# Gated delta-net block on eight cores: the constant matmuls taken out and the order of all steps rewritten

**Profile.** How to read it: one execution, slowest core, us unless ns; L and a number is a source line. 1 busy time by engine, 2 the same in 40 slices (tenths; PEclk the granted TensorE clock), 3 DMA queues, 4 the chain that set the end, 5 groups by cost and what they waited for, 6 DMA issues and landing times.

```text
span 427.1 us, 9592 instructions; the slowest of 8 cores (412.0 to 427.1 us)
## 1 busy us (share of the span) xinstructions
PE 360.7 (84%) x3287; PEld 278.8 (65%) x3287; DVE 323.6 (76%) x892; ACT 295.9 (69%) x885; POOL 226.2 (53%) x338
## 2 busy tenths in 40 slices
PE   3976775575888998899989997988999986999997
...
DVE  5689999998799865796999799999885342813353
...
POOL 2126648987360688840454389997348882100021
PEclk9999997886999998999999999899999996579999
...
DMA packets 46065, 14.62 MB, mean 34 GB/s; under 512 B 39008, under 2 KB 44448, under 8 KB 46016
## 3 DMA queue, kind: packets, MB, share of 16 engines
...
q10 hardware_dynamic: 720, 0.03, 0.1%
...
## 4 chain that ended last, share of the span: by engine, by line
PE 28%; POOL 27%; DVE 24%; DMA 8%; issue 6%; SPq 5%; ACT 2%; DVEq 0%; POOLq 0%; ACTq 0%
POOL laneA L626 10%; POOL laneT L623 10%; DVE vc L912 5%; DVE KQ L912 5%; PE ring L1409 4%; DVE UP L1013 4%; POOL gm L601 3%; DMA laneA<-to_lanes 3%; DMA to_lanes<-UP 2%; DMA xin<-_attn_hidden_states_dram 2%; PE ring L1391 2%; PE ring L1244 2%; POOL rO L638 2%; PE bank_o L1370 2%; DVE ssr L990 1%
## 5 line engine op out<-in xcount | busy, mean ns | idle before, releaser
L601 POOL TENSOR_TENSOR gm<-gparts,mle 128x512 fp32r<-128x512 f32 x48 | 49.7, 1057 | 54.7 <-PE ring L1176 33.0
L626 POOL TENSOR_TENSOR laneA<-laneA,laneT 96x30 f32<-96x30 f32 (+14 forms) x120 | 63.7, 531 | 9.4
L623 POOL TENSOR_TENSOR laneT<-laneA 96x30 f32<-96x30 f32 (+14 forms) x120 | 60.6, 505 | 8.9
L912 DVE SCALAR_TENSOR_TENSOR vc<-ring,cvv,vc 128x255 f32<-128x255 f32 (+1 forms) x144 | 57.9, 472 | 3.0 <-ACT vc L745 2.8
L912 DVE SCALAR_TENSOR_TENSOR KQ<-ring,ckq,KQ 128x255 f32<-128x255 f32 (+1 forms) x144 | 57.9, 473 | 2.8 <-ACT KQ L722 2.4
L638 POOL TENSOR_TENSOR rO<-ov,mhalf 128x8 f32<-128x8 f32 x12 | 19.8, 1647 | 66.1 <-DVE ov L1074 65.7
L1062 DVE SCALAR_TENSOR_TENSOR V<-bank_o,eG,V 128x128 f32<-128x128 f32 x48 | 16.7, 348 | 42.7 <-PE bank_o L1375 31.0
L1013 DVE SCALAR_TENSOR_TENSOR UP<-ring,cj,decays 128x256 f32<-128x256 f32 x96 | 39.2, 476 | 2.8 <-PE ring L1207 2.5
L1086 DVE SCALAR_TENSOR_TENSOR V<-V,rO,ring 128x128 f32<-128x128 f32 x96 | 26.4, 341 | 13.5 <-POOL rO L638 13.2
L1383 PE MATMUL ring<-negm,identb 128*128 128x512 bf16 x96 | 28.5, 419 | 8.8 <-DVE KQ L912 5.8
L664 ACT ACTIVATE junk<-V 128x128 f32<-128x128 f32 x96 | 29.1, 311 | 2.1 <-DVE V L1068 0.5
...
## 6 DMA issues: line engine op xcount, KB each, us to landing
...
```

Source lines behind the costliest of these rows:

```text
L601: ins = nc.gpsimd.tensor_tensor(out=gm[:, n, :, :, :], in0=bc(gparts[:, n, :, 2 * a:2 * a + 2].rearrange("p t h -> p h t"), 3, P), in1=mle ...
L623: link(nc.gpsimd.tensor_tensor(t, A[:, 0:m, j:j + 1].broadcast_to([LANES, m, n]), A[:, j:j + 1, j + 1:BLK].broadcast_to([LANES, m, n]), AL ...
L626: link(nc.gpsimd.tensor_tensor(w, w, t, ALU.add))
L912: ins = nc.vector.scalar_tensor_tensor(acc[:, n, s:T], src[:, n * T:n * T + T - s], wt(n)[:, TAPS - 1 - s:TAPS - s], acc[:, n, s:T], ALU.m ...
```

**Starting point.**

- time, median of 3 runs: 424.8 us (424.43 to 427.39)
- profiled execution, its own time: 428.78 us
- span of its slowest core (4): 427.1 us, 9592 instructions
- spans of all cores: 412.0 to 427.1 us
- mean granted TensorE clock by core: 0.932 to 0.963
- busy: PE, DVE, ACT, POOL: 360.7, 323.6, 295.9, 226.2 us

**Task.**

```python
xn = _layernorm(x)                                    # x: (32, 256, 128)
x = x + _L0_attn_ref(xn, ...) + _L0_ffn_ref(xn, ...)

# attention: gated delta net, 12 heads, DK = 64, DV = 128
q = silu(causal_depthwise_conv(xn @ Wq, conv_q))      # 4 taps
k = silu(causal_depthwise_conv(xn @ Wk, conv_k))
v = silu(causal_depthwise_conv(xn @ Wv, conv_v))
gk = -exp(A_log) * softplus(xn @ Wgk + dt_bias)
beta = sigmoid(xn @ Wb + b_b)
q = l2norm(q) * SCALE;  k = l2norm(k)
def step(S, inp):
    qt, kt, vt, bt, gt = inp
    S = S * exp(gt)
    delta = (vt - einsum('bhk,bhkv->bhv', kt, S)) * bt
    S = S + einsum('bhk,bhv->bhkv', kt, delta)
    return (S, einsum('bhk,bhkv->bhv', qt, S))
o = o * rsqrt(mean(o * o) + 1e-05) * g_norm_weight
o = (o * g * sigmoid(g)) @ Wo                         # g = xn @ Wg

# feed-forward with values rounded to FP4 in blocks of 16
h = silu(fp4_linear(xn, w_gate)) * fp4_linear(xn, w_up)
y = fp4_linear(h, w_down)                             # 128 -> 352 -> 128
```

**Modification.** The steps `KW` and their code are gone, and with them the constant `WARMERS`. The list `ORDER` holds the same other steps in another order. The rules by which ring banks are given out and read are the same, as are the two fixed banks. The step `ZBg`, which writes `gparts` on VectorE, now waits until GpSimd has read the last `gparts` of the batch before. The diff is cut: of the two lists their first lines, the stretch from the last batch's LOUT to its TSTORE, and their last lines are shown.

```diff
--- before.py
+++ after.py
...
 NW_QK, NW_TAPS, NW_GATES, NW_LATE = 2, 2, 5, 8
-WARMERS = 3
 
 
 ORDER = """
-    LN.0.0 LN2.0.0 XQ0.0.0 XN.0.0 XNr.0.0 ZB.0.0 QK.0.0 QK.1.0 QK.2.0 ZBr.0.0 XQ0.1.0 ZBe.0.0 QKr.0.0 ZBg.0.0 DDg.0.0
-    QKr.1.0 QKr.2.0 QKt.0.0 QKt.1.0 QKt.2.0 QK.3.0 QK.4.0 KW.0.0 XQ.0.0 QKs.0.0 QKr.3.0 QKr.4.0 QKs.1.0 KW.1.0 DD.0.0
...
-    TFETCH.0.2 MY.0.2 MYr.0.2 WO.1.1 MY.1.2 MZ.0.2 XR.0.1 MYr.1.2 LOUT.0.3 MZr.0.2 VP.3.3 MZ.1.2 MY2.0.2 MZr.1.2
-    WO.2.1 LLOAD.0.3 MY2r.0.2 MX.1.2 HQ.0.2 HQ.1.2 HQ.2.2 VPs.2.3 MY.2.2 HQ.3.2 XQ0.0.3 LANEP.0.3 LANEP.1.3 LANEP.2.3
-    LANEP.3.3 XQ0.1.3 LANEP.4.3 LANEP.5.3 MZ2r.0.2 SE.3.2 LANEP.6.3 MYr.2.2 MY2r.1.2 VP.4.3 SE.4.2 HT.0.2 HTr.0.2
-    VPr.3.3 MZ.2.2 SE.5.2 OT.3.1 MZr.2.2 SO.5.2 KW.6.2 VPr.4.3 VPt.3.3 SE.6.2 OTr.3.1 MX.2.2 MZ2r.1.2 SO.6.2 OT.4.1
-    LANEP.7.3 SE.7.2 SO.7.2 KW.7.2 SE.8.2 OTr.4.1 SO.8.2 VPt.4.3 MY2r.2.2 WO.3.1 SE.9.2 SO.9.2 MZ2.2.2 OT.5.1 MZ2r.2.2
-    SE.10.2 STORE.0.3 SO.10.2 OTr.5.1 SQ.8.2 TSTORE.0.3 VT.1.3 SE.11.2 SO.11.2 VP.5.3 SQ.9.2 SQ.10.2 SQ.11.2 SE.12.2
...
-    OTr.0.3 GP.4.3 OT.1.3 SE.17.3 SQ.17.3 SO.17.3 SQ.18.3 GP.5.3 XR.0.3 SO.18.3 SE.18.3 OSQ.0.3 OG.2.3 YO.0.3 GPr.4.3
-    OTr.1.3 OS.2.3 OG.3.3 OG.4.3 WO.0.3 OT.2.3 GPr.5.3 OG.5.3 OTr.2.3 WO.1.3 OT.3.3 WO.2.3 OT.4.3 OTr.3.3 OTr.4.3
-    WO.3.3 OT.5.3 OTr.5.3 WO.4.3 WO.5.3 YOr.0.3
+    LN.0.0 LN2.0.0 XQ0.0.0 XN.0.0 XNr.0.0 XQ0.1.0 ZB.0.0 QK.0.0 QK.3.0 QK.1.0 VP.0.0 ZBr.0.0 ZBe.0.0 QK.2.0 ZBg.0.0
+    QKr.0.0 QKt.0.0 QKr.1.0 LN.0.1 QKs.0.0 QT.0.0 QKt.1.0 VPr.0.0 DDg.0.0 QKr.2.0 QTr.0.0 QKr.3.0 QKs.1.0 QKt.2.0 QT.1.0
...
+    OT.2.1 GRr.10.3 GRr.11.3 HQ.0.2 MY.0.2 MYr.0.2 VPr.3.3 OTr.2.1 MY.1.2 LOUT.0.3 MZ.0.2 MYr.1.2 MY.2.2 MZ.1.2 MZr.0.2
+    MY2.0.2 VT.1.3 VPt.3.3 MZr.1.2 WO.1.1 MY2r.0.2 MX.1.2 VTr.1.3 VP.4.3 MZ2r.0.2 HQ.1.2 MYr.2.2 LLOAD.0.3 SE.3.2
+    VPr.4.3 LANEP.0.3 VP.5.3 MY2r.1.2 VPr.5.3 MZ.2.2 OT.3.1 MZr.2.2 SE.4.2 OTr.3.1 HQ.2.2 MX.2.2 OT.4.1 MZ2r.1.2 SE.5.2
+    VPt.5.3 SO.5.2 MY2r.2.2 HQ.3.2 XQ0.0.3 OT.5.1 SE.6.2 SO.6.2 GP.0.2 WO.2.1 MZ2.2.2 SE.7.2 VPs.2.3 VPt.4.3 SO.7.2
+    LANEP.1.3 LANEP.2.3 WO.3.1 SE.8.2 SO.8.2 OTr.4.1 XQ0.1.3 OTr.5.1 LANEP.3.3 VT.0.3 SE.9.2 MZ2r.2.2 SO.9.2 VPs.3.3
+    SQ.8.2 KT.0.3 VTr.0.3 SE.10.2 HT.0.2 WO.4.1 VPs.4.3 SQ.9.2 LANEP.4.3 SO.10.2 VPs.5.3 SE.11.2 SQ.10.2 LANEP.5.3
+    SO.11.2 WO.5.1 SE.12.2 GPr.0.2 LANEP.6.3 LANEP.7.3 SQ.11.2 GP.1.2 SO.12.2 HTr.0.2 XQ.0.3 SE.13.2 SQ.12.2 XQr.0.3
+    TSTORE.0.3 KT.1.3 STORE.0.3 SO.13.2 SE.14.2 SO.14.2 FETCH.0.3 SQ.13.2 YOr.0.1 KTr.0.3 VT.3.3 OS.0.2 SQ.14.2 SE.15.2
...
+    WO.4.2 OT.0.3 GPr.1.3 WO.5.2 OS.1.3 SQ.16.3 OG.1.3 OT.1.3 OTr.1.3 SE.17.3 YOr.0.2 SO.17.3 SQ.17.3 OG.2.3 GP.3.3
+    XR.0.3 SE.18.3 SO.18.3 OTr.0.3 GP.5.3 GPr.3.3 SQ.18.3 OSQ.0.3 OT.2.3 YO.0.3 OS.2.3 WO.0.3 GPr.4.3 OG.3.3 OG.4.3
+    WO.1.3 GPr.5.3 OTr.2.3 OT.3.3 WO.2.3 OT.4.3 OTr.3.3 OG.5.3 WO.3.3 OT.5.3 OTr.4.3 OTr.5.3 WO.4.3 WO.5.3 YOr.0.3
 """
@@ -171,8 +166,6 @@
     uses, free, frees, count = {}, list(range(NRING)), {}, [0] * NRING
     for kind, a, i in steps:
         free += frees.pop((kind, a, i), [])
-        if kind == "KW":
-            uses[kind, a, 0, i] = free[0], count[free[0]]
         if kind not in RING:
             continue
         for j in range(TAKES.get(kind, 1)):
@@ -952,6 +945,9 @@
                     dve.sem_inc(s_z, 1)
                 if kind == "ZBg":
 
+                    if not zero(i):
+                        dve.wait_ge(s_gm, cnt(i - 1, NP, NP))
+                        hold(dve)
                     if zero(i):
                         dve.wait_ge(s_seta, 1)
                         link(nc.vector.tensor_scalar(negA[:, :], negA[:, :], -1.0, None, ALU.mult))
@@ -1374,13 +1370,6 @@
                             pe.wait_ge(s_er, cnt(i, len(E_SLOTS), E_SLOTS.index(h + 6) + 1))
                             ins = mm(BO[:, 3 * P:4 * P], att(NT * h + 1), eps1[:, h % 2, :], start=True, stop=True)
                         ins.then_inc(s_bo, 1)
-                if kind == "KW":
-
-                    b, before = ring["KW", a, 0, i]
-                    if before:
-                        pe.wait_ge(ring_read[b], before)
-                    for n in range(WARMERS):
-                        mm(R[b][:, :], identb[:, :], bc(negm[:, :], 1, 4), start=True, stop=True)
                 if kind == "OT":
 
                     b = take("OT", a)
```

More of the change, by code:

```diff
@@ L54 @@
 NW_QK, NW_TAPS, NW_GATES, NW_LATE = 2, 2, 5, 8
-WARMERS = 3
 ORDER = """
-    LN.0.0 LN2.0.0 XQ0.0.0 XN.0.0 XNr.0.0 ZB.0.0 QK.0.0 QK.1.0 QK.2.0 ZBr.0.0 XQ0.1.0 ZBe.0.0 QKr.0.0 ZBg.0.0 DDg.0.0
-    QKr.1.0 QKr.2.0 QKt.0.0 QKt.1.0 QKt.2.0 QK.3.0 QK.4.0 KW.0.0 XQ.0.0 QKs.0.0 QKr.3.0 QKr.4.0 QKs.1.0 KW.1.0 DD.0.0
[L61 to L115, removed]
-    TFETCH.0.2 MY.0.2 MYr.0.2 WO.1.1 MY.1.2 MZ.0.2 XR.0.1 MYr.1.2 LOUT.0.3 MZr.0.2 VP.3.3 MZ.1.2 MY2.0.2 MZr.1.2
-    WO.2.1 LLOAD.0.3 MY2r.0.2 MX.1.2 HQ.0.2 HQ.1.2 HQ.2.2 VPs.2.3 MY.2.2 HQ.3.2 XQ0.0.3 LANEP.0.3 LANEP.1.3 LANEP.2.3
-    LANEP.3.3 XQ0.1.3 LANEP.4.3 LANEP.5.3 MZ2r.0.2 SE.3.2 LANEP.6.3 MYr.2.2 MY2r.1.2 VP.4.3 SE.4.2 HT.0.2 HTr.0.2
-    VPr.3.3 MZ.2.2 SE.5.2 OT.3.1 MZr.2.2 SO.5.2 KW.6.2 VPr.4.3 VPt.3.3 SE.6.2 OTr.3.1 MX.2.2 MZ2r.1.2 SO.6.2 OT.4.1
-    LANEP.7.3 SE.7.2 SO.7.2 KW.7.2 SE.8.2 OTr.4.1 SO.8.2 VPt.4.3 MY2r.2.2 WO.3.1 SE.9.2 SO.9.2 MZ2.2.2 OT.5.1 MZ2r.2.2
-    SE.10.2 STORE.0.3 SO.10.2 OTr.5.1 SQ.8.2 TSTORE.0.3 VT.1.3 SE.11.2 SO.11.2 VP.5.3 SQ.9.2 SQ.10.2 SQ.11.2 SE.12.2
-    SQ.12.2 SO.12.2 WO.4.1 SQ.13.2 SE.13.2 KT.0.3 VTr.1.3 KTr.0.3 SO.13.2 VPs.3.3 HT.1.2 HTr.1.2 OS.0.2 SQ.14.2
-    SE.14.2 GP.0.2 VPr.5.3 VT.3.3 SO.14.2 VTr.3.3 XQ.0.3 VPt.5.3 GP.1.2 XQr.0.3 SE.15.2 FETCH.0.3 SO.15.2 VT.2.3
-    GPr.0.2 WO.5.1 YOr.0.1 GPr.1.2 FU.0.3 FUr.0.3 SE.16.2 SO.16.2 FUm.0.3 VPs.4.3 OG.0.2 GP.2.2 SQ.15.2 SE.17.2
-    VTr.2.3 KW.6.3 GPr.2.2 SO.17.2 GP.3.2 SQ.16.2 FU.1.3 SO.18.2 FUr.1.3 FUm.1.3 SQ.17.2 YO.0.2 OT.0.2 OTr.0.2 SE.18.2
-    TFETCH.0.3 MY.0.3 GPr.3.2 MYr.0.3 OG.1.2 SQ.18.2 MY.1.3 WO.0.2 OSQ.0.2 MZ.0.3 MYr.1.3 GP.4.2 MZr.0.3 GPr.4.2
-    OS.1.2 OS.2.2 OG.2.2 OG.3.2 MZ.1.3 VPs.5.3 MZr.1.3 HQ.0.3 HQ.1.3 HQ.2.3 OT.1.2 MY2.0.3 MY2r.0.3 HQ.3.3 OTr.1.2
-    VT.5.3 MY.2.3 MYr.2.3 VTr.5.3 KW.7.3 MX.1.3 KT.1.3 MZ2r.0.3 WO.1.2 SE.3.3 OT.2.2 MY2r.1.3 OTr.2.2 OG.4.2 MZ.2.3
-    KTr.1.3 SE.4.3 WO.2.2 MZr.2.3 SE.5.3 SO.5.3 MX.2.3 SE.6.3 SO.6.3 GP.5.2 MZ2r.1.3 HT.0.3 SE.7.3 SO.7.3 OT.3.2
-    OT.4.2 OTr.3.2 SE.8.3 OTr.4.2 MY2r.2.3 XR.0.2 GPr.5.2 SO.8.3 VT.4.3 SE.9.3 SO.9.3 OG.5.2 VTr.4.3 MZ2.2.3 MZ2r.2.3
-    SE.10.3 SO.10.3 WO.3.2 SE.11.3 GP.0.3 SO.11.3 OT.5.2 GPr.0.3 OTr.5.2 HTr.0.3 SQ.8.3 SE.12.3 HT.1.3 SO.12.3 SQ.9.3
-    SQ.10.3 WO.4.2 SE.13.3 SO.13.3 GP.1.3 SQ.11.3 SQ.12.3 SQ.13.3 SQ.14.3 OS.0.3 SE.14.3 WO.5.2 GPr.1.3 SO.14.3 GP.2.3
-    OG.0.3 SQ.15.3 SE.15.3 SO.15.3 GPr.2.3 GP.3.3 HTr.1.3 OS.1.3 YOr.0.2 OG.1.3 OT.0.3 SE.16.3 SO.16.3 SQ.16.3 GPr.3.3
-    OTr.0.3 GP.4.3 OT.1.3 SE.17.3 SQ.17.3 SO.17.3 SQ.18.3 GP.5.3 XR.0.3 SO.18.3 SE.18.3 OSQ.0.3 OG.2.3 YO.0.3 GPr.4.3
-    OTr.1.3 OS.2.3 OG.3.3 OG.4.3 WO.0.3 OT.2.3 GPr.5.3 OG.5.3 OTr.2.3 WO.1.3 OT.3.3 WO.2.3 OT.4.3 OTr.3.3 OTr.4.3
-    WO.3.3 OT.5.3 OTr.5.3 WO.4.3 WO.5.3 YOr.0.3
@@ new lines @@
+    LN.0.0 LN2.0.0 XQ0.0.0 XN.0.0 XNr.0.0 XQ0.1.0 ZB.0.0 QK.0.0 QK.3.0 QK.1.0 VP.0.0 ZBr.0.0 ZBe.0.0 QK.2.0 ZBg.0.0
+    QKr.0.0 QKt.0.0 QKr.1.0 LN.0.1 QKs.0.0 QT.0.0 QKt.1.0 VPr.0.0 DDg.0.0 QKr.2.0 QTr.0.0 QKr.3.0 QKs.1.0 QKt.2.0 QT.1.0
+    DD.0.0 VP.1.0 QN.0.0 LN2.0.1 QKt.3.0 DDg.1.0 VPt.0.0 DD.1.0 QK.4.0 GC.0.0 VPr.1.0 QKs.2.0 QKs.3.0 QTr.1.0 QT.2.0
+    QKr.4.0 QTr.2.0 VPt.1.0 QK.5.0 QKt.4.0 QN.1.0 VP.2.0 GCr.0.0 QN.2.0 XN.0.1 QT.3.0 QKr.5.0 DDr.0.0 DDg.2.0 DD.2.0
+    SSr.0.0 VPr.2.0 DDr.2.0 XNr.0.1 DDg.3.0 QKt.5.0 DDr.1.0 QTr.3.0 QKs.4.0 GR.0.0 CJ.0.0 QKs.5.0 DD.3.0 GRr.0.0 GR.1.0
@@ new lines @@
+    ZB.0.1 DDg.4.0 VPt.2.0 ZBr.0.1 QN.3.0 QT.4.0 ZBe.0.1 QT.5.0 QTr.4.0 DD.4.0 QTr.5.0 GRr.1.0 GRr.2.0 GR.4.0 DDr.3.0
+    SSr.1.0 GRr.3.0 GR.2.0 QN.4.0 DDg.5.0 QN.5.0 CJ.1.0 SSr.2.0 GRr.4.0 DDr.4.0 CJ.2.0 DD.5.0 GR.3.0 GRr.8.0 GRr.5.0
+    VP.3.0 VPs.0.0 GRr.7.0 VPs.1.0 KT.0.0 VP.4.0 DDr.5.0 VPr.3.0 ZBg.0.1 GRr.6.0 GR.5.0 GRr.9.0 GRr.10.0 DDg.0.1 QK.0.1
+    VPr.4.0 GRr.11.0 DD.0.1 VP.5.0 DDr.0.1 QK.1.1 VPt.3.0 QKr.0.1 DDg.1.1 QKt.0.1 QKr.1.1 DD.1.1 LOUT.0.0 DDr.1.1
+    QKs.0.1 DDg.2.1 QK.2.1 QT.0.1 VPt.4.0 QK.3.1 FW.0.0 QKt.1.1 VPr.5.0 KTr.0.0 KT.1.0 XQ.0.0 VPs.2.0 QKs.1.1 FW.1.0
```

53 lines of the change are left out of this document (added).

**After the run.** The kernel now needs 2.4% more time.

| | before | after |
|---|---|---|
| time, median | 426.1 us (424.43 to 435.74) | 437.39 us (434.37 to 443.38) |
| ratio to before | | 1.024 (1.0166 to 1.0313) |
| profiled execution, its own time | 428.78 us | 434.37 us |
| span of its slowest core | 427.1 us (core 4) | 432.6 us (core 7) |
| spans of all cores | 412.0 to 427.1 us | 427.2 to 432.6 us |

The kernel became slower by 2.4%, 1.7 to 3.1 with its interval.

A forecast was written before the change was run, and what follows sets the result against it. Waits through VectorE and GpSimd were taken to bound the kernel until the last lane solve, TensorE behind it. The sum 424.8 - 2.5 - 3 - 5 + 2 = 416.3 us gave a forecast of 416, range 405 to 427.

The forecast's parts named there:

- the work behind the last lane solve: After the last batch's lane solve: TensorE bounds the kernel; only less TensorE work there or an earlier solve shortens the end.
- 3 us shorter: Upstream of the last solve: removing constant matmuls that end behind their slack and hold the next product gains 3 us.
- 28.5 us of constant matmuls: Whole kernel: 96 constant matmuls removed from TensorE, most filling time it would otherwise wait, so not worth 28 us.
- 2 us for the clock: Counted against the gain: with fewer columns streamed, the granted clock may sag in more stretches, costing 2 us.
- two steps of three constants behind the last store: Tail behind the last store: removing these constant matmuls, 6 x 0.42 us, gains 2.5 us.
- the prediction's way to the slower side: Busy middle and tail: clock stays at half, 10 to 15 us more, plus 5 of new waits: about 432 us; slower 0.17.
- Three slots taken out of the tail: Last batch's store moves from behind recurrence slot 10 to slot 13; about 6 us leaves the full tail, 5 us counted.
- VectorE, called nearly idle behind the solve: Behind the last lane solve: VectorE and GpSimd were said to be nearly idle while TensorE is full.
- The new wait of the gate step on the last mask product: Gate step: its new wait should already be met, as the step stands behind that mask product; no time was counted.

**Why the prediction was wrong.**

The prediction said 416 us, in a range of 405 to 427, from 424.8; measured was 437.39 us, a ratio of 1.024 to before. Faster by over 1% had been given a chance of 0.63.

**The main cause is the new order, not the loss of the constant matmuls.** With the order of before and only the constants taken out, the mean span of the shorter die (of the two groups of four cores the one that ended first), over all executions, was 416.9 us against 417.0 of before, and the one execution that could be compared took 424.62 us, within the 420.26 to 425.31 us of the kernel before beside it. With the new order and the constants put back, the same work as before took 443.07 us, 1.0446 times as long as before (1.0307 to 1.0586). Without constants on either side the new order costs 12.6 us of that span (429.5 against 416.9).

**Where it is lost.** The prediction looked only at the work behind the last lane solve and took the time up to it as given, or 3 us shorter. That is the step that failed. The last solve ended 8.1 us later (354.8 us instead of 346.7, mean of eight cores), or 9.7 us later than the 345.1 of the old order without constants. It began in the opening, which was in the diff and was not read: the first solve began at 72.7 us instead of 61.4. On core 4 VectorE was to do three blocks of value taps ahead of the last scaled Gram product where one block of other taps had stood, 4.7 us more, and stood 5.95 us instead of 0.94 for the input of the next batch, whose statistics had been moved ahead of taps that were ready. The Trainium skill, "PSUM — Partial Sum Buffer", section "Engine vs sequencer instructions", says that the queue of VectorE is strict FIFO; by that a wait at its head holds everything behind, and the trace agrees.

How much of the loss each part of the opening makes is only partly shown. With the first 133 steps back in the old sequence the first solve began at 67.4 us and the last ended 2.3 us earlier. The ratio, 1.0207 (1.007 to 1.0343), can't be told from 1.024, but the shorter die took 425.9 us instead of 429.5. On all eight cores the solve now stood behind a third mask product on GpSimd, which waited 5.2 us for TensorE while the lanes lay loaded. With only the statistics moved later, the first solve began 1.3 us earlier as a mean, later on core 4, and nothing was gained (1.0281, 1.0172 to 1.0389). So 9.0 of the 12.6 us are left with the old opening. The traces place 6.5 us of them at the start of the first solve (67.4 against 60.9 us) and 1.8 behind the last one (73.9 against 72.1); no run takes them away.

**The constants, by term.** Of 28.5 us of constant matmuls, 5.5 us were counted as gained, less 2 us for the clock. In the new order this was if anything too little: with the constants back it took 443.07 us against 437.39, and the shorter die 436.5 us against 429.5, 6 to 7 us. The two ratios, 1.0446 and 1.024, were taken beside different runs of before, and their intervals just overlap. In the old order the gain did not show (416.9 against 417.0 us). Of it 2.5 us were to come from two steps of three constants behind the last store; on core 4 one of the two ran before the last solve had ended, and the three matmuls left behind it took 1.46 us. The trace of before has 3.7 us more mean span than that of the old order without constants, but it is of a long execution (428.78 us), and others of the same kernel are as short.

**The clock.** The granted clock did fall, from 0.944 to 0.897 as a mean of the cores, in the opening above all (20:40 us: 0.57 to 0.80 by core, before 0.91 to 1.00). But the old order without constants fell as far (0.898; 0.55 to 0.83 at 20:40 us), its first solve still began at 60.9 us, and it was no slower. The clock was the chief term of the prediction's way to the slower side (432 us); the side and the size came near by luck, as the reason did not hold.

**Three slots taken out of the tail: 5 us.** The steps did move ahead of the store in the list and the gain did not come: 74.3 us behind the last solve, against 74.2 before and 72.1 in the old order without constants. The prediction took a place in the list for a place in time. When the last solve ended TensorE was still behind in its list, and on core 4 it had 734 matmuls to do from there, where the kernel before had 717. And the new list has the store of the turned lanes ahead of the plain store, which the prediction did not price. The turned store waits for a copy on GpSimd, so the plain one, which had been issued at the end of the solve, was issued 2.5 us behind it, and the fetches later too. The first product of the turned lanes came 13.9 us behind the start of that copy (mean of eight cores), where it had come at 11.7 and, in the old order without constants, at 11.1. All four kernels with the new list have this delay, but no run changed the two stores alone, so what it costs is read from the traces.

From that product to the end the kernel after takes 60.5 us, the old order 62.5 with constants and 60.9 without. The clock sets part of this: in the kernel before, the two cores whose clock was 1.00 at 360:380 us ended 69.1 and 69.4 us behind the last solve, the other six, at 0.57 to 0.83, 72.0 to 77.9. In the kernel after no core had 1.00 there (0.66 to 0.83), and all eight took 73.2 to 75.1 us. TensorE stood idle ahead of that product for 1.0 to 5.1 us, before for 0.6 to 3.5. With the constants back in the new order this idle time was at most 2.1 us, and what followed still took 61.0 us. So a shorter gap alone did not shorten the tail, and the clock's own share there stays open.

**Smaller points.** VectorE, called nearly idle behind the solve, was busy for 15.72 of 40 us there, which changes nothing in the sum. The new wait of the gate step on the last mask product was expected to be met. It is: on cores 4 and 7 the first operation behind it is never idle for it (its only idle time, 0.4 and 0.6 us, ends with ScalarE).
